# A top-k attention stage: the search for the 64th score folded into halves, the selection on GpSimd, keys in pieces of 128

## The edit

- Fold: DVE splits a unit's n scores into two halves and writes, into a work buffer, the elementwise larger ones to the first half and the smaller ones to the second. Rounds 0 to 3 of the search run on the first half alone, rounds 4 to 7 on all n. The fold of the next pair is put ahead of the last round of the present one.
- Selection: GpSimd makes the 0/1 mask from the scores (in place) and multiplies the exponentials by it, in two instructions.
- The negated maximum, the bias of the exponential, is written by ACT.
- Keys and memory keys lie in one row cut in pieces of 128, so a product with the values takes full + 1 pieces in place of t + 2; values are projected in 5 pieces of a batch in place of 4.
- Distances: scores are made two slots ahead in place of one, results turned two slots behind in place of one, the block's product and its normalisation one and two slots later; scores get 3 buffers, work and e 2.

```diff
-    MEM_SLOT, DIAG = TILES - 1, TILES
+    TAIL = TILE_PAIRS
+    CHUNKS = TILES + 1
     ROUNDS = TOPK // 8
-    RAW, MIXED, TURN, TURN_DIAG, OUT, SIDE = 0, 2, 4, 5, 6, 7
+    RAW, MIXED, TURN, TURN_REST, OUT, SIDE = 0, 2, 4, 5, 6, 7
...
+        v = sb("v", [P, CHUNKS, H, DH + 1])
+        mv = sb("mv", [MEM, H, DH])
         raw = sb("raw", [P, 2, MEM + N])
-        scores = sb("scores", [P, 2, 2, MEM + N])
-        work = sb("work", [P, 2, MEM + N])
+        scores = sb("scores", [P, 3, 2, MEM + N])
+        work = sb("work", [P, 2, 2, MEM + N])
         m8 = sb("m8", [P, 2, TOPK])
         neg_top = sb("neg_top", [P, 2, 1])
-        e = sb("e", [P, 2, MEM + N])
-        pT = sb("pT", [P, 2, TILES + 1, H, BLOCK])
+        e = sb("e", [P, 2, 2, MEM + N])
+        pT = sb("pT", [P, 2, CHUNKS, H, BLOCK])
...
+                def project_v(b, i):
+                    first = PAD + P * i - MEM
+                    rows = min(P, ROW - first)
                     for n in range(2):
-                        bank = side(("v", b, t, n))
-                        pe.matmul(bank, k.XA[:, b, PAD + P * t:PAD + P * (t + 1)], wkv[:, INNER + 512 * n:INNER + 512 * (n + 1)],
-                                  start=True, stop=True).then_inc(s["side_full"], 1)
+                        bank = side(("v", b, i, n))
+                        last = pe.matmul(bank[0:rows, :], k.XA[:, b, first:first + rows], wkv[:, INNER + 512 * n:INNER + 512 * (n + 1)],
+                                         start=True, stop=i > 0)
+                        if i == 0:
+                            last = pe.matmul(bank, k.ident[0:MEM, :], mv[:, 8 * n:8 * n + 8, :].rearrange("m h e -> m (h e)"),
+                                             start=False, stop=True)
+                        last.then_inc(s["side_full"], 1)
...
-                        for i in range(t):
-                            pe.transpose(psum[:, TURN, P * i:P * (i + 1)], e[:, j, MEM + P * i:MEM + P * (i + 1)], k.ident[:, :])
-                        pe.transpose(psum[0:MEM, TURN, P * MEM_SLOT:P * (MEM_SLOT + 1)], e[:, j, 0:MEM], k.ident[:, :])
-                        pe.transpose(psum[0:m, TURN_DIAG, 0:P], e[:, j, MEM + P * t:wide], k.ident[:, :]).then_inc(s["turned"], 1)
+                        for i in range(full):
+                            pe.transpose(psum[:, TURN, P * i:P * (i + 1)], e[:, pair % 2, j, P * i:P * (i + 1)], k.ident[:, :])
+                        pe.transpose(psum[0:rest, TURN_REST, 0:P], e[:, pair % 2, j, P * full:P * full + rest], k.ident[:, :]).then_inc(s["turned"], 1)
...
-                        for i in range(t + 2):
+                        for i in range(full + 1):
+                            rows = P if i < full else rest
                             for h4 in range(4):
                                 h = 4 * n + h4
-                                if i < t:
-                                    left, right = pT[:, blk % 2, i, h, :], v[:, i, h, :]
-                                elif i == t:
-                                    left, right = pT[0:m, blk % 2, DIAG, h, :], v[0:m, t, h, :]
-                                else:
-                                    left, right = pT[0:MEM, blk % 2, MEM_SLOT, h, :], mv[:, h, :]
-                                last = pe.matmul(psum[32 * h4:32 * (h4 + 1), OUT, (DH + 1) * n:(DH + 1) * (n + 1)], left, right,
-                                                 start=(i == 0), stop=(i == t + 1))
+                                last = pe.matmul(psum[32 * h4:32 * (h4 + 1), OUT, (DH + 1) * n:(DH + 1) * (n + 1)], pT[0:rows, blk % 2, i, h, :],
+                                                 v[0:rows, i, h, :], start=(i == 0), stop=(i == full))
...
-                for slot in range(SLOTS + 5):
+                for pair in range(2):
+                    raw_dots(pair)
+                    mix(pair)
+                for i in range(CHUNKS):
+                    project_v(0, i)
+                for slot in range(SLOTS + TAIL):
                     T, part = divmod(slot, TILE_PAIRS)
-                    if slot + 1 < SLOTS:
-                        raw_dots(slot + 1)
-                    if 0 <= slot - 1 < SLOTS:
-                        turn(slot - 1)
-                    if slot + 1 < SLOTS:
-                        mix(slot + 1)
-                    if slot % 2 == 1 and 0 <= (slot - 3) // 2 < SLOTS // 2:
-                        weigh((slot - 3) // 2)
+                    if slot + 2 < SLOTS:
+                        raw_dots(slot + 2)
+                    if 0 <= slot - 2 < SLOTS:
+                        turn(slot - 2)
+                    if slot % 2 == 0 and 0 <= (slot - 6) // 2 < SLOTS // 2:
+                        turn_output((slot - 6) // 2)
+                    if slot + 2 < SLOTS:
+                        mix(slot + 2)
                     if slot % 2 == 0 and 0 <= (slot - 4) // 2 < SLOTS // 2:
-                        turn_output((slot - 4) // 2)
-                    if part == 2 and values_due(T):
-                        project_v(*values_due(T))
-                    if part == 3 and T >= 1:
+                        weigh((slot - 4) // 2)
...
                 def copy_scores(pair):
+                    if pair >= 3 and selects(2 * pair - 6):
+                        act.wait_ge(s["p_done"], 1 + selected(2 * pair - 5))
                     for j in range(2):
                         unit = 2 * pair + j
                         act.wait_ge(s["mixed"], 1 + unit + 1)
                         for lo, hi in parts(0, extent(unit)[1]):
-                            last = copy(scores[:, pair % 2, j, lo:hi], psum[:, MIXED + j if lo == 0 else RAW + j, 0:hi - lo])
+                            last = copy(scores[:, pair % 3, j, lo:hi], psum[:, MIXED + j if lo == 0 else RAW + j, 0:hi - lo])
                         last.then_inc(s["copied"], 1)
 
                 def exps(pair):
+                    act.wait_ge(s["top"], 1 + 2 * pair + 2)
+                    act.activation(neg_top[:, :, :], m8[:, :, 0:1], ACT.Copy, scale=-1.0).then_inc(s["neg_top"], 1)
                     act.wait_ge(s["neg_top"], 1 + pair + 1)
                     for j in range(2):
                         wide = extent(2 * pair + j)[1]
-                        act.activation(e[:, j, 0:wide], scores[:, pair % 2, j, 0:wide], ACT.Exp, bias=neg_top[:, j, :]).then_inc(s["e_done"], 1)
+                        act.activation(e[:, pair % 2, j, 0:wide], scores[:, pair % 3, j, 0:wide], ACT.Exp, bias=neg_top[:, j, :]).then_inc(s["e_done"], 1)
...
-                        if t:
-                            copy(pT[:, blk % 2, 0:t, :, cols], psum[:, TURN, 0:P * t].rearrange("p (i h q) -> p i h q", i=t, q=QB))
-                        copy(pT[0:MEM, blk % 2, MEM_SLOT, :, cols], psum[0:MEM, TURN, P * MEM_SLOT:P * (MEM_SLOT + 1)].rearrange("p (h q) -> p h q", q=QB))
-                        copy(pT[0:m, blk % 2, DIAG, :, cols], psum[0:m, TURN_DIAG, 0:P].rearrange("p (h q) -> p h q", q=QB)).then_inc(s["turn_evac"], 1)
+                        if full:
+                            copy(pT[:, blk % 2, 0:full, :, cols], psum[:, TURN, 0:P * full].rearrange("p (i h q) -> p i h q", i=full, q=QB))
+                        copy(pT[0:rest, blk % 2, full, :, cols], psum[0:rest, TURN_REST, 0:P].rearrange("p (h q) -> p h q", q=QB)).then_inc(s["turn_evac"], 1)
...
+                def fold(p):
+
+                    if 2 * p >= 2 * SLOTS or not selects(2 * p):
+                        return
+                    for j in range(2):
+                        unit = 2 * p + j
+                        n, h = extent(unit)[0], half(unit)
+                        dst, src = work[:, p % 2, j, :], scores[:, p % 3, j, :]
+                        dve.wait_ge(s["copied"], 1 + unit + 1)
+                        dve.tensor_tensor(dst[:, 0:h], src[:, 0:h], src[:, h:n], ALU.max).then_inc(s["folded"], 1)
+                        dve.tensor_tensor(dst[:, h:n], src[:, 0:h], src[:, h:n], ALU.min).then_inc(s["folded"], 1)
+
                 def pair(p, between):
 
                     parity = p % 2
                     cols = [extent(2 * p + j)[0] for j in range(2)]
                     rounds = ROUNDS if selects(2 * p) else 1
                     for r in range(rounds):
-                        src = [work[:, j, 0:cols[j]] if r else scores[:, parity, j, 0:cols[j]] for j in range(2)]
+                        if rounds == 1:
+                            src = [scores[:, p % 3, j, 0:cols[j]] for j in range(2)]
+                        else:
+                            src = [work[:, parity, j, 0:half(2 * p + j) if r < ROUNDS // 2 else cols[j]] for j in range(2)]
                         for j in range(2):
                             if r:
                                 dve.wait_ge(s["removed"], 1 + count["removed"] - 1 + j)
+                            elif rounds == 1:
+                                dve.wait_ge(s["copied"], 1 + 2 * p + j + 1)
                             else:
```

(127 more changed lines are left out.)

56 lines of the change are left out of this document (22 added, 34 removed).

## The computation

```python
def _L0_attn_b_ref(x, Wq, Wkv, pre_proj, mem_k, mem_v, Wout, bout):
    H, DH, M, TOPK = 16, 64, 16, 64
    b, n, _ = x.shape
    ...
    k = jnp.concatenate([jnp.broadcast_to(mem_k, (b, H, M, DH)), k], axis=2)
    v = jnp.concatenate([jnp.broadcast_to(mem_v, (b, H, M, DH)), v], axis=2)
    j = n + M
    dots = jnp.einsum('bhid,bhjd->bhij', q, k) * SCALE
    dots = jnp.einsum('bhij,hk->bkij', dots, pre_proj)
    mask_value = -jnp.finfo(dots.dtype).max
    causal = jnp.triu(jnp.ones((n, j), bool), j - n + 1)
    dots = jnp.where(causal, mask_value, dots)
    kth = jax.lax.top_k(dots, TOPK)[0][..., -1:]
    dots = jnp.where(dots < kth, mask_value, dots)
    attn = jax.nn.softmax(dots, axis=-1)
    out = jnp.einsum('bhij,bhjd->bhid', attn, v)
    out = out.transpose(0, 2, 1, 3).reshape(b, n, H * DH)
    return out @ Wout + bout
```

## The kernel as it stood

| what | value |
|---|---|
| median of 3 runs | 5798.12 us |
| profiled execution, its span | 5793.93 us, 5792.2 us |
| granted TensorE clock, whole span | 0.905 |
| 2240 to 4000 us: DVE search and selection, summed over its groups | about 1784 us |
| ACT busy per 200 us of the stage | 65 to 82 us |
| POOL busy between 2420 and 4000 us | about 6 us |
| DVE neg_top, x128 | 20.8 us, mean 162 ns |
| DVE recip of the row sums, idle before it | 76.6 us, after PE's product with the values |
| DVE MAX8 on new scores, idle before it | 43.5 us, after ACT's copy of the scores |
| DVE TENSOR_TENSOR 128x1024 f32, in the stacks | 1212 ns |
| POOL TENSOR_TENSOR 128x128, 128x512, 128x1024 f32 | 436, 1288, 1904 to 2360 ns |
| POOL TENSOR_SCALAR 128x128 f32 | 302 ns |

### Its profile

How to read it: one execution, slowest core, us unless ns; L and a number is a source line. 1 busy time by engine, 2 the same in 40 slices (tenths; PEclk the granted TensorE clock), 3 DMA queues, 4 the chain that set the end, 5 groups by cost and what they waited for, 6 DMA issues and landing times. The chain is left out here.

```text
span 5792.2 us, 137900 instructions
## 1 busy us (share of the span) xinstructions
PE 4949.5 (85%) x53334; PEld 3142.3 (54%) x53334; DVE 4467.9 (77%) x8591; ACT 3358.8 (58%) x7305; POOL 2310.7 (40%) x3182
## 2 busy tenths in 40 slices
PE   4775999999999996667677677675999999999997
PEld 1332666666666664334334344343666666666665
DVE  5996777777777774898998998995777777777775
ACT  2432777777777774334334333332677777777775
POOL 1222666666666662000000000000666666666663
PEclk7997999999999998877777787776999999999999
DMA  0000222222222221000000000000222222222221
GB/s 17 0 0 27 73 74 66 77 65 74 64 78 67 74 63 38 2 1 2 1 1 2 1 2 1 1 2 22 72 71 70 74 68 74 64 74 66 78 65 38
DMA packets 162493, 247.30 MB, mean 43 GB/s; under 512 B 36228, under 2 KB 56640, under 8 KB 161734
## 3 DMA queue, kind: packets, MB, share of 16 engines
q1 hardware_dynamic: 161862, 238.65, 15.8%
HBM read 36.15 MB, written 1.05 MB: 6 GB/s over the span
## 5 line engine op out<-in xcount | busy, mean ns | idle before, releaser
L940 POOL TENSOR_TENSOR f_rope<-f_rope,f_t 128x1024 f32<-128x1024 f32 x384 | 906.4, 2360 | 522.2 <-DVE f_t L854 522.2
L953 POOL TENSOR_TENSOR f_rope<-f_rope,f_rn 128x1024 f32<-128x1024 f32 x384 | 731.2, 1904 | 57.1 <-POOL f_rn L932 3.0
L490 PE MATMUL psum<-f_wqkv,f_xs 128*128 128x512 f32 x1536 | 731.4, 599 | 23.0 <-DVE f_t L854 23.0
L859 DVE TENSOR_REDUCE f_ss<-f_sq 128x16 f32<-128x1024 f32 x384 | 459.7, 1197 | 338.3 <-ACT f_sq L721 335.9
L1733 DVE MAX8 tk_m<-tk_work 128x8 f32<-128x408 f32 (+28 forms) x1624 | 679.7, 461 | 0.0
L1772 POOL TENSOR_TENSOR X<-tk_y,X 128x128 f32<-128x128 f32 x16 | 7.0, 436 | 1663.2 <-ACT tk_y L1678 1663.2
L1738 DVE MATCH_REPLACE8 tk_work<-tk_m,tk_work 128x408 f32<-128x408 f32 (+28 forms) x1392 | 624.9, 458 | 0.0
L684 ACT ACTIVATE f_kT<-psum 64x512 f32<-64x512 f32 (+1 forms) x960 | 485.5, 525 | 84.4 <-PE psum L481 74.5
L721 ACT ACTIVATE f_sq<-psum 128x1024 f32<-128x1024 f32 x384 | 393.5, 1025 | 218.7 <-PE psum L490 218.4
L854 DVE TENSOR_TENSOR f_t<-psum,f_rot 128x1024 f32<-128x1024 f32 x384 | 466.0, 1214 | 0.0
L850 DVE TENSOR_TENSOR f_rope<-psum,f_rot 128x1024 f32<-128x1024 f32 x384 | 465.2, 1212 | 0.0
(11 more groups left out here) (237 smaller groups left out, 10080.9 us busy)
## 6 DMA issues: line engine op xcount, KB each, us to landing
f_v<-f_v_tok SPq DMA_DIRECT2D x1152, 128.0 KB, 2.4
f_v<-f_v_tok SPq DMA_DIRECT2D x768, 64.0 KB, 2.0
f_wqkv<-in_Wqkv SPq DMA_DIRECT2D x36, 512.0 KB, 4.0
f_wo<-in_Wo SPq DMA_DIRECT2D x12, 512.0 KB, 4.3
f_w<-in_W SPq DMA_DIRECT2D x12, 341.0 KB, 3.2
f_w<-in_W SPq DMA_DIRECT2D x24, 64.0 KB
tk_wkv<-in_Wkv SPq DMA_DIRECT2D x1, 1024.0 KB
out<-y_tok SPq DMA_DIRECT2D x4, 256.0 KB, 2.5
```

Source lines behind the costliest of these rows:

```text
L490: last = pe.matmul(psum[:, n, :], xs[:, j % 2, :], wqkv[:, INNER * which + 512 * n:INNER * which + 512 * (n + 1)], start=True, stop=True)
L859: dve.tensor_reduce(ss[:, H * half:H * (half + 1)], sq[:, half, :, :], AX_X, ALU.add).then_inc(s[f"{name}_ss"], 1)
L940: pool.tensor_tensor(part, part, t2[:, half, :, :], ALU.add).then_inc(s[f"{name}_added"], 1)
L953: pool.tensor_tensor(part, part, rn[:, H * half:H * (half + 1)].unsqueeze(2).to_broadcast([P, H, DH]), ALU.mult).then_inc(s[f"{name}_norme ...
```

## A guess before measuring

VectorE was taken to set the pace: about 290 us net work off it, plus 50 us of waits, less 25 us, made 315 us and 5483 us. Predicted 5480 us, range 5420 to 5560.

## On the chip

New time over old: 0.945, so faster.

The changed kernel takes 5481.67 us (median of 4 runs, 5469.22 to 5485.4) against 5797.19 us before, a ratio of 0.945 with a 95% interval of 0.944 to 0.947: 316 us less. The profiled execution has a span of 5483.6 us, 309 us less than the profiled one of before; in it the stages ahead of the selecting attention end 3 us later than before, so the whole gain lies in the stage that the diff touches.

A forecast was written before the change was run, and what follows sets the result against it.

The forecast's parts named there:

- VectorE sets the pace: Selecting attention: VectorE busy 180 of 180 us in wide tiles, 173 of 200 with narrow ones; work leaving it leaves the time.
- Eight operations per unit at half width: Search on VectorE: four MAX8 and four MATCH_REPLACE8 in each of 232 units, 0.15 us less each, about 280 us off.
- The fold's price: Added on VectorE: 464 elementwise operations of about 150 columns, 0.22 to 0.33 us each, 100 to 150 us, say 120.
- Masked multiply and negation: Both leave VectorE, taking 111 us and 21 us of its work with them.
- The reciprocal's wait of 76.6 us: VectorE's wait before the reciprocal mostly vanishes, as the block's product is issued a slot earlier; perhaps 50 us become time.
- fill, drain and narrow tiles: 25 us taken back for longer fill and drain and for narrow tiles, where TensorE and ScalarE then set the pace.
- GpSimd's two operations: Selection on GpSimd: about 1.3 us a unit, 300 us in a stage of some 1450, off the path behind a slot of slack.
- The way to the slower side: GpSimd and VectorE block each other at the memory, the 290 us gain goes, about 5820 us; slower had chance 0.03.

## Afterwards

### Why the prediction was right

The prediction was 5480 us, the kernel takes 5481.67 us. The main cause of the gain is the work taken from VectorE, which is busy 94% of the search before and after: its busy time there fell by 297 us and the search by 315 us. The largest part is the fold: with it alone undone the kernel took 5660.44 us, 179 us more. But the sum came out closer than its terms did.

- VectorE sets the pace. Right, and shown both ways: undoing the fold, the selection's move and the negation's move one by one cost 179, 100 and 28 us, close to the work that each put back, while the kernel with none of the three but with the new order and the smaller work of TensorE (1004 us in place of 1141) gained 10 us. The four numbers add up to 317 us.
- Eight operations per unit at half width, forecast at 280 us from a step of 0.15 us between 304 and 152 columns. The groups of the two operations lost 158 + 148 = 306 us. The step was right for the kernel before (463 ns for 304 columns and 314 ns for 152 over the whole stage). On top of it, operations of the same width became a little shorter in the changed kernel (459 and 304 ns), which the prediction had no term for; why they did is open.
- The fold's price, said to be 120 us. It is 142 us, 306 ns for each operation on half of a unit's columns: as dear as a MAX8 of that width. This error and the one before nearly cancel.
- Masked multiply and negation, 111 and 21 us. Moved back alone they cost 100 and 28 us. That the negation's 28 us come near its 21 us is luck: in the kernel before, the next instruction started 0.06 us after it (2412.16 and 2412.22 us), so that it cost VectorE less than its 162 ns. Moved back, it was put directly behind the MAX8 that it needs, which is an estimated 14 us of the 28 us, and GpSimd held it up, to 313 ns on average.
- The reciprocal's wait of 76.6 us "should mostly vanish", with perhaps 50 us becoming time, less 25 us for fill, drain and narrow tiles. This is the weak step, though its net of 25 us was near. The wait fell to 17.2 us, but 69 us of waiting for ScalarE's negation came in its place. The idle time of VectorE in the search fell by 18 us, from 103 to 85. With the new order and pieces, and fold, selection and negation on VectorE, it fell by 32 us and the kernel gained 10 us; but there the negation stood in a dearer place than before: it started 0.04 us after the end of its neighbour, where it had started 0.08 us ahead of it. That is 14 us over the 116 pairs that search, and without it the gain would be about 24 us, an estimate. Nor is the new wait a cost of that semaphore: with a second buffer for the maxima it was gone, the kernel took 5471.41 us, and 103 us of idle time stood in front of other instructions. The wait belongs to the entry into each batch's narrowest tile: 60 of the 69 us lie in these four stretches, and with the second buffer VectorE waited 68.3 us in the same stretches, against 67.5 us. In the first of them a slot has 0.34 us of search, and VectorE waits 8.05 us, first for the end of GpSimd's selection and then for work that TensorE and ScalarE do in turn.
- GpSimd's two operations, said to be 1.3 us a unit and 300 us in all. They take 1.86 us (1036 + 823 ns) and 431 us. GpSimd stayed nearly off the path, as the result is wanted a slot later; ScalarE waited 119.5 us for it before copying scores, and with the selection back on VectorE, where this wait was gone, VectorE's idle time was 82 us in place of 85 us.
- The way to the slower side, GpSimd and VectorE holding each other up. It did not happen to the search: all 16 MAX8 of 252 columns ran beside a selecting GpSimd and took 410 ns, and 417 ns with GpSimd idle; MATCH_REPLACE8 of that width took 404 and 409 ns. It did happen to the fold, which seldom meets GpSimd (in one slot of a wide tile GpSimd was done at 2503.08 us and the fold began at 2508.82 us), and there GpSimd was the one that waited. Once in the changed kernel the fold and GpSimd's compare of 104 columns started together, at 3645.34 us: the compare took 1.06 us, where the other three of that width took 0.54 us. With the second buffer for the maxima, GpSimd's multiply of 416 columns started at 2368.90 us beside a running fold and took 2.03 us, where the other three took 1.07 us; the fold's operations kept their duration of 0.38 us:

```profile
2368.73 0.38 DVE L1742 TENSOR_TENSOR tk_work<-tk_scores 128x220 f32<-128x220 f32 x1
2368.90 2.03 POOL L1808 TENSOR_TENSOR tk_e<-tk_scores,tk_e 128x416 f32<-128x416 f32 x1
2369.02 0.38 DVE L1743 TENSOR_TENSOR tk_work<-tk_scores 128x220 f32<-128x220 f32 x1
2369.32 0.38 DVE L1742 TENSOR_TENSOR tk_work<-tk_scores 128x224 f32<-128x224 f32 x1
2369.62 0.38 DVE L1743 TENSOR_TENSOR tk_work<-tk_scores 128x224 f32<-128x224 f32 x1
```

The Trainium skill, "GPSIMD Engine Reference", section "Specifications", says the two engines share their SBUF interfaces and names as contended the VectorE instructions with two SBUF inputs or in a mode that uses both ports. The traces agree: the fold reads two inputs and met contention, MAX8 and MATCH_REPLACE8 read one wide input and their durations did not grow.

What remains open is why search operations of the same width are a little shorter in the changed kernel, and what the new order and the pieces would give with the negation in its old place.

### What to carry to other kernels

Price a change by the busy time that it takes from the engine that sets the pace, and take no credit for a shortened wait until it is clear what that engine will meet next: a wait moves along the in-order queues to the next semaphore of the same slow slot. A search for the largest k of n in rounds can run its first half on the larger ones of n/2 pairs: the k/2 largest of these are all among the k largest of the row, since at most each of them and its partner can be larger than the next. The other half of the rounds then runs on all that is left. Here that took 306 us of rounds and cost 142 us of fold. Extra distance between engines is worth little by itself (10 us measured, about 24 us by the estimate above), but keeps a faster step from meeting its neighbours: the fold gave 159 us without it and 179 us with it. And a small instruction that needs the result of the one in front of it is better put one place later: here the place alone was worth an estimated 14 us.

### What the runs showed of the hardware that was not expected

- GpSimd's TENSOR_SCALAR (compare with a value per row, float32) is slower than its TENSOR_TENSOR: 1562 ns against 1264 ns for 512 columns, 602 against 458 ns for 128. That is (1562 - 602) / 384 = 2.5 ns a column against 2.1 ns. In the stacks a TENSOR_SCALAR of 128 columns took 302 ns, half as much. The Trainium skill, "GPSIMD Engine Reference", section "Engine selection", calls operations of one input on GpSimd roughly line-rate; by this measurement that does not hold for a compare with a value per row. For TENSOR_TENSOR the same page's section "Elementwise — side-by-side cycle accounting" has about 2.6 cycles per element at 1.2 GHz, an estimate of 2.2 ns, and the trace agrees.
- A VectorE operation on 128x2 elements, the negation, took 162 ns before and 313 ns on average (169 to 541) when it was put back on VectorE in the changed kernel, where GpSimd selects the pair before at that time; with GpSimd idle, in the kernel with the new order and all three back on VectorE, 169 ns. It was held until GpSimd's instruction was over: the compare ended at 2509.44 us and the negation, begun at 2509.10 us, at 2509.46 us. The MATCH_REPLACE8 right behind a held negation was drawn out too (0.44 us for 164 columns, where the next one took 0.31 us for 168). So GpSimd held up the smallest of VectorE's instructions and not the wide ones of the search. That the negation runs in a mode with both ports would fit the rule of the Trainium skill that is cited above; no row shows the mode.
- In these cases the one that ran first ran on: the negation met a GpSimd instruction that was running, and VectorE waited; GpSimd's multiply met a fold that was running, and GpSimd waited (2.03 us in place of 1.07 us).
- In the kernel before, a value load behind a MAX8 and the negation behind a MATCH_REPLACE8 each started 85 ns ahead of their neighbour's end. The negation put directly behind the MAX8 whose maxima it needs started 34 ns after that one's end (medians over the pairs that search). So the place of even the smallest instruction cost 0.12 us each time.
- The granted TensorE clock over the search, a mean between its two levels of 1.2 and 2.4 GHz, was 0.76 before and 0.85 after, with TensorE busy 70% of the search before (1141 of 1632 us) and 73% after (958 of 1317 us). VectorE set the pace in both, so it bought no time that a run here shows.
